# Another written-out order for the steps of two streams in a transformer block with routed experts

## The chip, the cores and the metric

The kernel runs on one core of a Trainium2 chip. Its metric is the device time of one execution in microseconds, the median of several runs. The engines are PE (TensorE, matrix products and transposes; its weight loads have a row of their own, PEld), DVE (VectorE), ACT (ScalarE), POOL (GpSimd) and SP (SyncE, which issues most DMAs).

## The reference

A batch of 8 sequences, each with 64 image tokens and 128 text tokens of width 192, goes through one block:

```
h = concat(patches(x) @ W + b, txt)
n = layernorm(h)
h = h + attn_block(n)        # n -> ln1 -> windowed attention (12 heads of 16, window 64)
                             #      and a linear "ssm" attention on the same ln1 output
                             # so = ln(ssm_out);  x2 = n + (ao + so) @ out_w + out_b
                             # attn_block = x2 + mlp(ln(x2))   (hidden width 768, gelu)
n = layernorm(h)
h = h + ffn_block(n)         # x = n + causal attention(ln1(n)) @ proj
                             # ffn_block = x + moe(ln2(x))
moe: logits = x @ w_g; top 2 of 8 experts, softmax of the two chosen logits,
     at most cap tokens of each expert; per expert gelu(x @ fc + b) @ pj + b
```

All of it is float32, but for the masks and the counting matrices.

## The kernel before, in words

The 8 sequences are 4 pairs. Two pairs at a time are in work, as streams x and y, each with its own PSUM half (`ps_x`, `ps_y`, four banks) and its own SBUF buffers. There are two turns (u = 0 and 1), and a turn of a stream is 63 steps: 40 of phase a (the attention, the ssm branch and the MLP) and 23 of phase f (the second attention up to the router's logits). A pair is three tiles of 128 tokens, and the 12 heads are three groups of four.

The steps, with the lines that show in the profile:

- `h0`: the patch embedding (PE, seven products of one bank), copied by ACT (L844).
- `ln0`, `ln1x`, `ln0x`: statistics on DVE (L1005, L1009), a power on POOL (L1347, L1350), two normalised outputs on DVE (L1024: `xhat`, then `xln`).
- `xT`: six transposes on PE (L510), scaled and shifted by ACT into `xnT` (L853).
- `qkv` (three groups): two products on PE; ACT writes the keys (L888) and the values (L844), DVE the queries (L1034). The third group's product waits for the first group's queries.
- `S`, `R`, `ST`, `V`: scores on PE, their row maxima on DVE (L1044 and L1046), the maxima transposed on PE (L645) and added to the queries on DVE (L1054); then the transposed scores, exponentials on ACT (L898), the product with the values on PE, its copy by ACT (L844) and the division on DVE (L1066 to L1074). A group's `S` waits for the group before to be reduced, a group's `ST` for the group before's copy.
- `aproj`, `sqkv`, `sST`, `sV`, `so`, `sox`, `soT`, `out`: the projection, the ssm branch, its norm and the output product.
- `lnm`, `lnmx`, `mT`, `m1`, `m2`: norm, packed transposes (L516), six hidden column blocks with gelu on ACT (L945), and the second product with the residual on DVE (L1125). The first `m2` waits for all six gelu blocks.
- `fproj`, `ln2`, `ln2x`, `x2T`, `logit`: projection, residual (L1130), norm, transposes, the router's product. POOL also forms the sum `hx_all` (L1371) and the copy `xh_all` (L1374) there.

What sets the order: each engine has one queue, and the queues of all four are written by one function, `all_turns`, which walks the string `WOVEN`. A letter x or y stands for the next step of that stream; an engine that has a part in that step gets its instructions there. Inside a queue nothing overtakes. Whichever stream reaches `logit` second (`first_to` reads this from the string; it is y) also runs the first choice of experts (`choose`, `ranks`, `find_slots`) on DVE and PE. SP's queue does not depend on the string. After the two turns the rest of the routing and the eight experts follow, the same in both kernels.

Of the kernel before, what the change touches and what calls it, by code (L numbers as in the profile page):

```python
# [88 lines left out]
def build(nc, d, out):  # L89
    ctx = ExitStack()  # L90
    with ctx:
# [228 lines left out]
        def named(ph, some):  # L320
# [8 lines left out]
                    + times(("fproj", "ln2", "ln2x", "x2T", "logit"), 1)))  # L329


        WOVEN = ("xxyyxyxxyxxxyxyxyxyxyxyxxyxxyxyxyxyxyxyxyxxyxyyyxyxyyxyxyxyxxxyx"
                 "xxyyxyyxyxyxxxyxyxyxyyyyxyxyyxyxyxyxyxyxxyxyxyxyyxxyyxxxyxxyyyxy"
                 "xyxyyxyxyxyxyxyxyxyxyxxyxxyxyxyxyxyxyxyxxyxyyyxyxyyxyxyxyxxxyxyx"
                 "yxxyyyxxyxyxxxyxyxyyyyxyxyyxyxyyxyxyxyxyxyxyxyxyyxxyxyyxyxyy")
        assert WOVEN.count("x") == WOVEN.count("y") == TURNS * len(turn_steps)

        def first_to(c, step):

            k = turn_steps.index(step)  # L340
            place = [[i for i, w in enumerate(WOVEN) if w == n][k] for n in "xy"]
            return place[c.index] == min(place)

        def all_turns(eng, parts):

            at = {w: iter([(u, *step) for u in range(TURNS) for step in turn_steps]) for w in "xy"}
            for w in WOVEN:
                u, ph, name, g = next(at[w])
# [1190 lines left out]
```

## Time and profile before

| | |
|---|---|
| median of 3 runs | 674.32 us (668.84 to 676.16) |
| the profiled execution | 675.05 us, its span 673.3 us |
| PE busy | 557.0 us (83%) |
| PEld, DVE, ACT, POOL busy | 367.5, 300.5, 179.8, 132.6 us |
| mean granted clock of PE | 0.88 of full speed |
| two turns of the streams | 0 to 486 us |
| rest of routing, scatter, experts, gather | 486 to 673 us |

The span lies between the first and the last instruction of the profiled execution; 1.75 us lie around it. The granted clock has two levels, 1.0 (2.4 GHz) and 0.5 (1.2 GHz); a number between them is a stretch that holds both. In timelines a row is: start in us, duration, engine, line, operation, out<-in, shape, count, and in brackets the engine's idle time just before and what ended it.

### The profile page before, as it was taken

The numbers are of one execution on the slowest core, as the hardware profiler recorded it, in microseconds if no ns is written. First come the engines' busy times: TensorE is split into PE (matmuls) and PEld (weight loads), VectorE is DVE, ScalarE is ACT, GpSimd is POOL, SyncE is SP. The second block draws the span as 40 slices with busy tenths as digits, with TensorE's granted clock in tenths as the row PEclk, the third lists the DMA queues.
The fourth block names the chain that finished last, engine by engine and source line by source line (L and its number), as shares of the span: only waits on it lengthen the run. The fifth ranks groups of instructions, "written<-read, shape, count | busy, mean of one in ns | idle before, by whom it ended". The sixth has DMA issues, their size and how long they took to land.

```text
span 673.3 us, 11596 instructions
## 1 busy us (share of the span) xinstructions
PE 557.0 (83%) x4952; PEld 367.5 (55%) x4952; DVE 300.5 (45%) x770; ACT 179.8 (27%) x283; POOL 132.6 (20%) x203
## 2 busy tenths in 40 slices
PE   6897988699997869989888799887603999999980
PEld 5554555566654656545456467544601666666650
DVE  1466576743666456465485453656330111111104
ACT  1423431123333213134220224233100322222220
POOL 5100011421100133100024231001251222222230
PEclk9799996799999669699677799999655999999995
DMA  8690000000000000000000002400012244444206
GB/s 234 165 341 3 2 1 2 1 0 1 1 2 2 13 12 19 19 2 1 2 7 25 7 0 54 100 3 1 1 47 68 72 121 112 120 118 119 80 23 216
DMA packets 39314, 35.66 MB, mean 53 GB/s; under 512 B 12790, under 2 KB 33501, under 8 KB 39263
## 3 DMA queue, kind: packets, MB, share of 16 engines
q1 hardware_dynamic: 36574, 29.59, 15.7%
q0 software_dynamic: 2688, 5.33, 2.6%
q8 instruction: 39, 0.64, 0.4%
q14 instruction: 13, 0.10, 0.0%
HBM read 23.08 MB, written 11.82 MB: 52 GB/s over the span
## 4 chain that ended last, share of the span: by engine, by line
PE 70%; DVE 16%; ACT 5%; DMA 3%; issue 3%; POOL 2%; DVEq 0%; POOLq 0%; SPq 0%; ACTq 0%
PE ps_y L499 36%; PE ps_x L499 31%; DVE negm_y L1046 2%; DVE negm_x L1046 2%; PE ps_x L516 1%; DVE xhat_x L1024 1%; DVE work_y L1100 1%; DVE g_work_x L1303 1%; DVE xhat_y L1024 1%; DMA xb_rows<-xh_all,r_sidx 1%; DVE work_x L1100 1%; PE ps_y L510 1%; POOL xb_rows L1379 1%; PE ps_x L510 1%; DVE st_y L1005 1%
## 5 line engine op out<-in xcount | busy, mean ns | idle before, releaser
L1286 DVE TENSOR_TENSOR work_y<-ps_y,b_pj 120x192 f32<-120x192 f32 x32 | 11.4, 358 | 125.0 <-PE ps_y L499 125.0
L499 PE MATMUL ps_y<-work_y 16*64 16x64 f32 (+5 forms) x960 | 38.8, 322 | 4.2 <-ACT OT_y L906 3.0
L499 PE MATMUL ps_x<-work_x 16*64 16x64 f32 (+5 forms) x960 | 38.8, 321 | 2.3 <-ACT OT_x L906 1.5
L975 ACT ACTIVATE work_x<-ps_x,b_fc 128x480 f32<-128x480 f32 x32 | 19.4, 658 | 75.6 <-PE ps_x L499 75.6
L499 PEld LDWEIGHTS ps_y<-work_y 16*64 16x64 f32 (+3 forms) x960 | 25.4, 164 | 22.0 <-issue 14.6
L499 PEld LDWEIGHTS ps_x<-work_x 16*64 16x64 f32 (+3 forms) x960 | 25.5, 164 | 19.5 <-issue 16.1
L1402 POOL TENSOR_TENSOR OT_x<-OT_x,rec_x 128x384 f32<-128x384 f32 x6 | 6.0, 995 | 151.2 <-DVE rec_x L1071 151.2
L1434 POOL DMA_INDIRECT home_rows<-work_y,home x32 | 32.0, 1001 | 8.5 <-issue 8.5
L499 PE MATMUL ps_y<-w_tok,work_x 128*120 128x192 f32 x192 | 32.0, 326 | 0.0
L499 PE MATMUL ps_y<-w_m,work_x 128*120 128x192 f32 x192 | 31.9, 326 | 0.0
L499 PEld LDWEIGHTS ps_y<-w_tok,work_x 128*120 128x120 f32 x192 | 31.0, 183 | 0.7 <-issue 0.7
L499 PEld LDWEIGHTS ps_y<-w_m,work_x 128*120 128x120 f32 x192 | 31.1, 183 | 0.0
L1379 POOL DMA_INDIRECT xb_rows<-xh_all,r_sidx x24 | 23.6, 985 | 32.2 <-DVE r_sidx L1206 19.1
L516 PE MATMUL ps_x<-identf,work_y 120*128 120x120 f32 x64 | 9.1, 290 | 24.6 <-DMA work_y<-xb_rows 24.6
L1432 POOL TENSOR_TENSOR pool_carrier<-eps 128x1 f32<-128x1 f32 x32 | 5.9, 186 | 101.0 <-DVE work_y L1286 100.3
L499 PE MATMUL ps_x<-g_work_y,w_fc 128*128 128x480 f32 (+1 forms) x64 | 24.2, 622 | 1.3 <-ACT g_work_y L933 1.3
L516 PEld LDWEIGHTS ps_x<-identf,work_y 120*128 120x128 f32 x64 | 7.2, 152 | 29.6 <-issue 29.6
L1348 POOL TENSOR_TENSOR ve_x<-mv_x,eps 128x3 f32<-128x3 f32 x10 | 1.9, 191 | 108.2 <-DVE mv_x L1009 108.2
L499 PE MATMUL ps_x<-g_work_y,w_m 128*128 128x480 f32 (+1 forms) x64 | 22.6, 597 | 0.0
L499 PE MATMUL ps_y<-work_y,V_y 64*32 64x192 f32 (+1 forms) x384 | 17.4, 376 | 5.2 <-DVE work_y L1100 3.5
L898 ACT ACTIVATE work_x<-ps_x 128x1792 f32<-128x1792 f32 x8 | 13.3, 1665 | 30.8 <-PE ps_x L499 30.8
L1066 DVE STREAM_TRANSPOSE rec_x<-OT_x 128x384 f32<-128x384 f32 x18 | 10.3, 574 | 25.0 <-ACT OT_x L844 14.3
(291 smaller groups left out, 1121.7 us busy)
## 6 DMA issues: line engine op xcount, KB each, us to landing
xb_rows<-hx_all SPq DMA_DIRECT2D x10, 289.5 KB, 5.9
work_y<-xb_rows SPq DMA_DIRECT2D x8, 361.9 KB, 5.7
home_rows<-hx_all SPq DMA_DIRECT2D x8, 288.0 KB, 5.9
w_m<-e_pj_dram SPq DMA_DIRECT2D x4, 576.0 KB, 4.5
w_tok<-e_pj_dram SPq DMA_DIRECT2D x4, 576.0 KB, 3.9
w_fc<-e_fc_dram SPq DMA_DIRECT2D x8, 144.0 KB, 2.3
w_m<-e_fc_dram SPq DMA_DIRECT2D x8, 144.0 KB, 2.3
work_x<-home_rows SPq DMA_DIRECT2D x2, 576.0 KB, 4.9
```

The costliest lines, as they stand in the source:

```text
L499: return pe.matmul(out_, lhsT, rhs, start=start, stop=stop, skip_group_check=skip)
L510: last = pe.transpose(tile_cols(c.ps[0:HALF, s, 0:COLS], t), c.xhat[:, t, s * HALF:(s + 1) * HALF], identf[:])
L516: return [pe.transpose(ps[:, s, at], rows[:, s * P // 2:s * P // 2 + P], identf[0:n, 0:n]) for s in range(2)]
L898: act.activation(c.PT[g % 2][:], c.ps[:, :, 0:W_FULL], ACT.Exp).then_inc(SEM[f"{c.n}_P"], 1)
L975: act.activation(heT[:, m, :], ps[:, 0:CAP], ACT.Gelu, bias=b_fc[j][:, m:m + 1]).then_inc(SEM[n + "he"], 1)
L1024: dve.tensor_scalar(c.norms[name].dst(t), c.norms[name].src(t), c.mv[:, t, 0:1], rs[:, t:t + 1], ALU.subtract, ALU.mult).then_inc(SEM[f"{c ...
L1046: dve.tensor_reduce(c.negm[:, 1:3, :, HD + g].rearrange("p t h -> p h t"), c.ps[:, :, IMG:W_Q].rearrange("p h (t k) -> p h t k", t=2), AX, ...
L1066: dve.transpose(c.rec[:], o).then_inc(SEM[f"{n}_div"], 1)
L1100: dve.tensor_tensor(c.PT[g % 2][:], c.ps[:, :, 0:W_FULL], keep01[:].unsqueeze(1).to_broadcast([P, GH, W_FULL]), ALU.mult)\
L1286: dve.tensor_tensor(ob[j][:, t, :], Y.ps[0:SLOTS, 2 + t % 2, 0:D], b_pj[j][0:SLOTS, :], ALU.add)\
L1379: pool.indirect_dma_start(out=xb_dram, out_offset=bass.IndirectOffsetOnAxis(ap=R.sidx[:, p, t, k:k + 1], axis=0), in_=xh_all[:, p, t, :], ...
L1434: pool.indirect_dma_start(out=home_dram, out_offset=bass.IndirectOffsetOnAxis(ap=home[j][:, t:t + 1], axis=0), in_=ob[j][:, t, :], in_offs ...
```

## The change

The string `WOVEN` is another one. The steps of each stream, their instructions, their waits and their buffers are the same; only the places change at which one stream's steps stand among the other's, on PE, DVE, ACT and POOL at once. SP's queue is the same.

```diff
-        WOVEN = ("xxyyxyxxyxxxyxyxyxyxyxyxxyxxyxyxyxyxyxyxyxxyxyyyxyxyyxyxyxyxxxyx"
-                 "xxyyxyyxyxyxxxyxyxyxyyyyxyxyyxyxyxyxyxyxxyxyxyxyyxxyyxxxyxxyyyxy"
-                 "xyxyyxyxyxyxyxyxyxyxyxxyxxyxyxyxyxyxyxyxxyxyyyxyxyyxyxyxyxxxyxyx"
-                 "yxxyyyxxyxyxxxyxyxyyyyxyxyyxyxyyxyxyxyxyxyxyxyxyyxxyxyyxyxyy")
+        WOVEN = ("xxxxyyxyxxyxyxyxyxyxyxyxxyxxyxyxyxyxyxyxyxxyxyyyxyxyyxyxyxyxxxyx"
+                 "xyxyxyyyxxyxyyxxyxxyyyyxyxyxyxyxyxyxyxyxxyxyxyxyyxxyyxxyxyxyyxxy"
+                 "yyxxyyxxyxyxyxyxyxyxyxyxxyxxyxyxyxyxyxyxyxxyxyyyxyxyyxyxyxyxxxyyxx"
+                 "xyxyyxyxyxyxxyyxxyyyyyxyxyxyxyyyxyxyxyxyyxyxyxyxyxxyxyyxyxy")
```

The places that matter most, as pieces of the difference of PE's queue (before is -, the change is +).

First, PE, the end of y's MLP (`m1`, then `m2`) and the start of x's phase f (`xT`, then `qkv`), in the first turn; the second turn has the same piece. `w_m` with `work_y` is y's `m1`, with `g_work_y` y's `m2`:

```order
-L499 MATMUL ps_y<-work_y,w_m 128x384 x8
-L510 MATMUL ps_x<-identf,xhat_x 96x128 x6
-L499 MATMUL ps_y<-work_y,w_m 128x384 x4
-L499 MATMUL ps_x<-xnT_x,w_qk_ffn 128x384 x2
-L499 MATMUL ps_x<-w_v_ffn,xnT_x 128x192 x2
+L499 MATMUL ps_y<-work_y,w_m 128x384 x12
+L510 MATMUL ps_x<-identf,xhat_x 96x128 x6
 L499 MATMUL ps_y<-w_m,g_work_y 128x192 x18
```

x's first `qkv` stood between y's `m1` and y's `m2`; now all three stand behind `m2`, and x's transposes are all that is left between the two. On ACT the scaling for x moves behind y's last two gelus, and on DVE x's first queries move behind y's statistics.

Second, PE, the end of the first turn (`b_tok`, `w_tok` with `xT_in` is `h0` of the second turn, `w_g` is `logit`, `w_proj_ffn` is `fproj`):

```order
 L510 MATMUL ps_x<-identf,xhat_x 96x128 x6
+L499 MATMUL ps_y<-work_y,V_y 32x128 x8
+L499 MATMUL ps_y<-work_y,V_y 32x192 x8
 L499 MATMUL ps_x<-w_g,xnT_x 128x8 x6
-L499 MATMUL ps_y<-work_y,V_y 32x128 x8
-L499 MATMUL ps_y<-work_y,V_y 32x192 x8
+L499 MATMUL ps_y<-w_proj_ffn,OT_y 128x192 x9
 L499 MATMUL ps_x<-b_tok,ones_row 128x192
 L499 MATMUL ps_x<-w_tok,xT_in_x 128x192 x6
-L499 MATMUL ps_y<-w_proj_ffn,OT_y 128x192 x9
 L510 MATMUL ps_y<-identf,xhat_y 96x128 x6
```

y's last `V` stands ahead of x's `logit`, and y's `fproj` ahead of x's `h0` rather than behind it. Further on, x's `xT` moves from ahead of y's `h0` to behind it, and on DVE and POOL x's `ln0` moves behind y's `ln2`.

Third, PE, the end of the second turn:

```order
+L499 MATMUL ps_y<-work_y,V_y 32x128 x8
+L499 MATMUL ps_y<-work_y,V_y 32x192 x8
 L499 MATMUL ps_x<-w_proj_ffn,OT_x 128x192 x9
-L499 MATMUL ps_y<-work_y,V_y 32x128 x8
-L499 MATMUL ps_y<-work_y,V_y 32x192 x8
 L499 MATMUL ps_y<-w_proj_ffn,OT_y 128x192 x9
 L510 MATMUL ps_x<-identf,xhat_x 96x128 x6
+L510 MATMUL ps_y<-identf,xhat_y 96x128 x6
 L499 MATMUL ps_x<-w_g,xnT_x 128x8 x6
-L510 MATMUL ps_y<-identf,xhat_y 96x128 x6
```

From the second turn's `S` on, y follows x by the same step (`ST` of x, `ST` of y, `V` of x, `V` of y) and no longer by one or two steps less. The two transposes now stand next to each other, with x's `logit` behind both.

## Rows read from the trace of the kernel before

**Rows 1.** The page: the chain that ended last, by engine.

```profile
PE 70%; DVE 16%; ACT 5%; DMA 3%; issue 3%; POOL 2%; DVEq 0%; POOLq 0%; SPq 0%; ACTq 0%
```

**Rows 2.** Timeline of the start, ACT and PE (start, us, engine, line, operation).

```profile
17.05 1.52 ACT L844 ACTIVATE mask_t_full<-ps_x 64x64 bf16<-64x64 f32 x6
17.28 1.13 PE L510 MATMUL ps_x<-identf,xhat_x 128*96 128x128 f32 x6 [1.31 <-DVE xhat_x L1024]
18.45 1.23 ACT L853 ACTIVATE xnT_x<-ps_x,affine 96x384 f32<-96x384 f32 x2
```

**Rows 3.** Timeline behind y's `m1`, first turn, PE and ACT.

```profile
161.98 1.56 PE L499 MATMUL ps_x<-xnT_x,w_qk_ffn 96*128 96x384 f32 x4
162.09 1.05 ACT L945 ACTIVATE g_work_y<-ps_y,b_m 128x384 f32<-128x384 f32 x2 [0.76 <-PE ps_y L499]
```

**Rows 4.** Stretch: us, busy PE, PEld, DVE, ACT, POOL, clock, DMA; `m1` to `S`, turn two.

```profile
398.65:418.98 20.33, 20.33 (x99) 14.13 (x97) 8.53 (x37) 7.45 (x15) 4.57 (x10) 1.00 0.11 30
```

**Rows 5.** Timeline of PE, from x's last transposes of the first turn.

```profile
222.52 1.54 PE L510 MATMUL ps_x<-identf,xhat_x 128*96 128x128 f32 x6 [1.18 <-DVE xhat_x L1024]
224.81 2.73 PE L499 MATMUL ps_x<-w_g,xnT_x 96*128 96x8 f32 x12 [0.76 <-ACT xnT_x L853]
227.47 1.90 PE L499 MATMUL ps_y<-work_y,V_y 128*32 128x128 f32 x32
...
233.89 3.09 PE L499 MATMUL ps_y<-w_proj_ffn,OT_y 128*128 128x192 f32 x18
241.37 1.67 PE L510 MATMUL ps_y<-identf,xhat_y 128*96 128x128 f32 x6 [4.39 <-DVE xhat_y L1024]
243.80 2.73 PE L499 MATMUL ps_y<-w_g,xnT_y 96*128 96x8 f32 x12 [0.76 <-ACT xnT_y L853]
...
247.80 1.00 PE L499 MATMUL ps_y<-b_tok,ones_row 1*128 1x192 f32 x2
...
252.74 2.08 PE L499 MATMUL ps_x<-xnT_x,w_qk_attn 96*128 96x384 f32 x4
```

**Rows 6.** The stretch behind x's transposes, columns as in rows 4.

```profile
246.40:252.74 6.34, 6.34 (x21) 5.50 (x22) 2.75 (x14) 1.25 (x2) 0.00 (x0) 0.50 0.00 0
```

**Rows 7.** Timeline of the second turn's scores and values, PE and DVE.

```profile
421.55 1.75 DVE L1046 TENSOR_REDUCE negm_x<-ps_x 128x8 f32<-128x1536 f32 x1
425.38 1.56 PE L499 MATMUL ps_y<-xnT_y,w_qk_ffn 96*128 96x384 f32 x4
427.43 1.46 PE L499 MATMUL ps_y<-xnT_y,w_qk_ffn 96*128 96x384 f32 x4
435.77 0.93 PE L499 MATMUL ps_y<-mask_full,identb 128*128 128x448 bf16 x4 [1.55 <-DVE negm_y L1046]
446.19 1.66 DVE L1054 SCALAR_TENSOR_TENSOR work_y<-work_y,q_rows,ps_y 128x384 f32<-128x384 f32 x3
452.85 0.93 PE L499 MATMUL ps_x<-mask_t_full,identb 128*128 128x448 bf16 x4
454.88 0.93 PE L499 MATMUL ps_y<-mask_t_full,identb 128*128 128x448 bf16 x4
458.76 1.13 PE L499 MATMUL ps_y<-g_work_y,V_y 128*32 128x128 f32 x32 [0.72 <-ACT g_work_y L898]
```

**Rows 8.** Timeline of the end of the second turn, PE and DVE.

```profile
465.69 1.13 PE L499 MATMUL ps_y<-work_y,V_y 128*32 128x128 f32 x32
468.94 1.46 DVE L1074 TENSOR_TENSOR OT_y<-OT_y,rec_y 128x384 f32<-128x384 f32 x1
470.46 5.83 PE L499 MATMUL ps_y<-w_proj_ffn,OT_y 128*128 128x192 f32 x18 [3.63 <-DVE OT_y L1074]
480.72 1.66 PE L510 MATMUL ps_y<-identf,xhat_y 128*96 128x128 f32 x6 [1.25 <-DVE xhat_y L1024]
```

**Rows 9.** The same steps in turns one and two, by stretch, columns as in rows 4.

```profile
81.80:99.40 17.60, 15.76 (x196) 9.30 (x196) 12.16 (x22) 6.29 (x11) 2.00 (x2) 1.00 0.01 2
319.30:341.00 21.70, 19.88 (x196) 11.08 (x196) 12.19 (x22) 6.33 (x11) 2.00 (x2) 0.76 0.01 2
```

More of the change, by code:

```diff
@@ L329, in build @@
                     + times(("fproj", "ln2", "ln2x", "x2T", "logit"), 1)))
-        WOVEN = ("xxyyxyxxyxxxyxyxyxyxyxyxxyxxyxyxyxyxyxyxyxxyxyyyxyxyyxyxyxyxxxyx"
-                 "xxyyxyyxyxyxxxyxyxyxyyyyxyxyyxyxyxyxyxyxxyxyxyxyyxxyyxxxyxxyyyxy"
-                 "xyxyyxyxyxyxyxyxyxyxyxxyxxyxyxyxyxyxyxyxxyxyyyxyxyyxyxyxyxxxyxyx"
-                 "yxxyyyxxyxyxxxyxyxyyyyxyxyyxyxyyxyxyxyxyxyxyxyxyyxxyxyyxyxyy")
+        WOVEN = ("xxxxyyxyxxyxyxyxyxyxyxyxxyxxyxyxyxyxyxyxyxxyxyyyxyxyyxyxyxyxxxyx"
+                 "xyxyxyyyxxyxyyxxyxxyyyyxyxyxyxyxyxyxyxyxxyxyxyxyyxxyyxxyxyxyyxxy"
+                 "yyxxyyxxyxyxyxyxyxyxyxxyxxyxyxyxyxyxyxyxxyxyyyxyxyyxyxyxyxxxyyxx"
+                 "xyxyyxyxyxyxxyyxxyyyyxyxyxyxyyyxyxyxyxyyxyxyxyxyxyxxyxyyxyxy")
         assert WOVEN.count("x") == WOVEN.count("y") == TURNS * len(turn_steps)
```

## The prediction

> **What bounds the kernel now.** I read the page's chain first, then PE's timeline over the two turns, then the granted clock by stretch. The chain puts 70% of the span on PE and 16% on DVE [rows 1]: PE works through its queue almost without a break, and the breaks are short waits for a reduction, a division or a normalised tile that comes just behind the product it follows. So the order matters only where it sets such a break, and a break is worth what PE stands still, plus what it does to PE's clock. The second part is not small: the same 196 products of the two turns take 17.60 us at 2.4 GHz and 21.70 us where part of the stretch has 1.2 GHz [rows 9], so one such spell costs 4.1 us with no other work done. Everything behind 486 us is the same work in the same order in both kernels; I let it move as a block with the end of the turns.
>
> I take each place in the string that moves something, at the clock the trace shows, and walk through it.
>
> **The start.** x's `xhat` no longer waits on DVE for y's statistics, so x's transposes could start up to 1.31 us earlier on PE [rows 2]. But ACT must lay out the masks before it scales them, without a pause: the last masks end at 17.05 + 1.52 = 18.57, and the scaling began at 18.45 already, the two overlapping a little [rows 2]. The first projection needs the scaling. Gain: 0. Bounds: 0.1 slower to 1.3 us faster (all of the break).
>
> **y's MLP, twice.** Today the last `m1` ends at 161.98 and x's first `qkv` covers the last two gelus, which run from 162.09 to 163.14 [rows 3]. In the stretch from y's `m1` to x's `S` PE has no break at all, 20.33 busy of 20.33 us [rows 4]. In the new order only x's six transposes stand between. They moved from inside `m1` to its end, so they are the cover: the gelus end 163.14 - 161.98 = 1.16 us after `m1`, the transposes fill about 0.7 (the row of six at 1.2 GHz has 1.54, [rows 5], about half of that at 2.4), and PE stands still for about 0.45, say 0.5 us. Behind it, the three `qkv` in a row need x's first queries before the third; on DVE these now stand behind y's residual and statistics. The third `qkv` starts two projections, 2 x 2.05 = 4.1 us, after `m2` (425.38 to 427.43, [rows 7]), and DVE is busy in only 8.53 us of the whole stretch [rows 4], so I let that cover hold. Twice 0.5: **+1.0 us**. Bounds: 0 (ACT is faster than that in time) to 2 x 1.2, if the transposes cover nothing.
>
> **Between the turns.** Three breaks stand here: 0.76 ahead of x's `logit`, 4.39 ahead of y's transposes, 0.76 ahead of y's `logit` [rows 5]. The new order, from the end of x's transposes at 223.95 (222.52 plus 1.43 to the product that can follow): y's `V` takes 1.84 (227.47 to the next product), to 225.8; x's `logit` 2.66, to 228.5, its scaled input long there. y's `fproj` needs the copy and the division behind `V`: in the second turn that takes 470.46 - 465.69 - 1.13 = 3.64 us, of which 0.9 is a slow L1074 (1.46, [rows 8]), so 2.75 here: 228.6. `fproj` at 1.2 GHz takes 5.83 [rows 8], mostly in the slow spell that covers this place today: to about 234.1. x's `h0` follows; y's transposes can start 4.39 after `fproj` as today, since DVE's and POOL's chain is the same and x's `ln0` now stands behind it: 238.5, against 241.37. `h0` at 2.4 GHz has 14 passes of the width of `fproj`'s 18, 14/18 x 3.09 = 2.4 us [rows 5], so PE is free at 236.6 and waits 1.9. From 238.5 on at 1.2 GHz, as today: transposes 1.67, break 0.76, y's `logit` and x's transposes together 247.80 - 243.80 = 4.00, y's `h0` 252.74 - 247.80 = 4.94 [rows 5]. The last of these, now x's transposes, ends at 249.9. Today y's `h0` hid ACT's scaling behind them; now nothing does, and PE waits another 0.76 before x's `qkv`: 250.65 against 252.74. **-2.1 us**. POOL's copy of y's `xhat` now runs ahead of x's power, but x's `xT` has y's `logit` and `h0` as cover, 7.5 us. Bounds: 0 (a wait on DVE behind x's moved statistics eats it) to -5.9 (all three breaks gone).
>
> Expert choosing on DVE sits at its old place behind y's `logit`; x's `xln` moved behind it and is not needed until x's `out`. The other pieces of the string move steps on engines that had nothing in between (x's `m1` around y's `sox`, and around y's `soT` in turn two): 0. There y's transposes at L510 come one `m1` later, and today's first turn has that order.
>
> **The second turn's phase f.** Counted from x's first `S` at 418.98 (0 below), all at 2.4 GHz, the stretch from there to the last `V` being at full clock today. An `S` or `ST` takes 2.03 (452.85 to 454.88), a `V` 1.06 of its 1.13 before the next can follow, with 0.72 of waiting for the exponential [rows 7]; the large reduction on DVE 1.75, with the small one ahead of it 2.1, the three additions L1054 1.66 [rows 7]. Three y projections run from 2.0 to 8.0. Then x and y alternate `S`, and DVE is the limit: x's second group is reduced by 12.25, y's first by 14.35, x's third by 16.6, y's second by 18.7; x's additions end at 20.4. y's last `S` had to wait for 18.7 (a break of 1.7), is reduced by 23.05, transposed, added by 25.4 (a break of 2.0 ahead of y's `ST`, with nothing of x left to put there). From y's first `ST` at 25.5: its `V` pair ends at 30.4, and each further group is 2 x 2.03 + 2 x 1.06 + 0.72 = 6.9, so y's last `V` starts at 43.3. Today it starts at 465.69 - 418.98 = 46.7: 3.4 ahead. That is given back in the tail. x's `fproj` has only y's `V` as cover for x's division: it starts at 45.9 after 1.6 of break, y's at 49.0. On DVE y's residual, then x's `xhat`, then y's statistics stand in a row, with POOL's sum (as under [rows 8]'s L1074) holding up `xhat`. With both `fproj` at 2.4 GHz (3.1 each, [rows 5]) y's transposes start at 58.4; with y's at 1.2 GHz, as today, at 60.5; with both, at 63.3. Behind that come transposes, x's `logit` and y's `logit`, 1.66 + 2.73 + 2.73 = 7.1 at 1.2 GHz, where today 1.66 + 0.76 + 2.73 = 5.2 do from 480.72 on [rows 5, 8], to 485.9, since x's `logit` stood in a break. The turns end at 65.5, 67.6 or 70.4, against 66.9 today. I take the middle, since today's breaks of this size also end in 1.2 GHz: **+0.7 us**. Bounds: -1.4 to +3.5.
>
> **Sum.** 0 + 1.0 - 2.1 + 0.7 = -0.4 us, against the profiled execution's 675.05 (span 673.3 and 1.75 around it), 674.65. That execution is 0.73 above the median of the runs, so against the median the forecast is 673.9.
>
> **The rivals.**
>
> *The clock stays up between the turns (faster).* Today y's transposes follow 4.39 us of standstill, and the stretch behind, up to x's `qkv`, has PE without a pause at 0.50 of full clock [rows 6]. In the new order the standstill is 1.9 us with `h0` ahead of it. If PE is then at 2.4 GHz, the pieces after 238.5 take 0.8 + 0.76 + 1.4 + 2.4 + 0.7 + 0.76 = 6.8 in place of 12.1 (the products halved, the waits for ACT kept), and x's first projection, 2.08 with most of it slow, another 0.6 less: -5.9. 673.9 - 5.9 = **668.0**. Against it: a break of 1.18 us, at 222.52 [rows 5], was enough for slow products elsewhere. The Trainium skill (TensorE: Matmul & The Clock Gate, Part 1) says that the throttled clock is the default and activity releases it, which speaks for a gain by this way wherever breaks are filled, and against the second turn's new breaks; the 0.50 behind the 4.39 us break agrees with it. Chance 0.13.
>
> *The new breaks in phase f pull the clock down (slower).* Ahead of y's last `S` and first `ST` the new order stands still 1.7 and 2.0 us, where the longest break today is 1.55 [rows 7] and the clock held. If PE falls to 1.2 GHz there, that is a spell like that of [rows 9], 4.1 us, and both `fproj` then run slow (+3.5 in place of +0.7): 673.9 + 4.1 + 2.8 = **680.8**. It decides from the moment the 1.7 and 2.0 us breaks, which lie only one `S`, one `ST` and one transpose of R apart, show 0.5 behind them instead of 1.0; at either of them alone I expect none. With the gain between the turns gone as well it would be 682.9. Chance 0.22.
>
> *It only shifts waits (nothing).* DVE sets the pace wherever the streams alternate, so breaks may come back elsewhere in the same size: 674.3, inside the forecast's own case. Together with the forecast: chance 0.65. Its own range is 670.0 to 677.8: below, the tail at its fast end (-2.1) and no break behind y's MLP (-1.0) with 0.8 for the median's own uncertainty; above, the tail at its slow end (+2.8) and 1.1 of the gain between the turns lost.
>
> **Numbers.** One per cent, 6.7 us, is about what a measurement can tell here, since three runs of one kernel lie 7.3 us apart. Faster means below 667.6: half of the first rival and a little more, 0.08. Slower means above 681.1: half of the second with the lost gain, and a tail, 0.15. The rest, 0.77, is within. The range 668 to 681.5 takes in both rivals' times.
>
> **What the new profile would show.** y's `m2` with a break of about 0.5 us for ACT L945 in both turns; y's transposes between the turns about 3 us earlier, with a break near 1.9 in place of 4.39; a break of 0.76 ahead of x's second-turn `qkv`; breaks of 1.7 and 2.0 in the second turn's scores; x's `fproj` waiting 1.6 and y's not at all; y's last transposes behind a break of about 4. I am wrong if phase f of the second turn shows 0.5 clock before its last `V`, if a break above 1 us appears at x's third `qkv` or its `xT`, or if the turns end more than 5 us off 486.

## The result

The changed kernel takes 663.17 us (median of 6 runs, 661.50 to 666.89) against 671.58 us for the kernel before beside it (668.44 to 676.16): ratio 0.985, 95% interval 0.981 to 0.990. The forecast was 673.9 us and no change, with a range from 668.0. The time fell out of the range on the fast side. A ratio here is taken over the runs within 1.5% of their kernel's fastest, medians over all of them, so the two can differ a little.

From the page of the changed kernel: the span, the busy times of the engines, the clock by slices, and the chain:

```profile
span 659.7 us, 11596 instructions
PE 544.0 (82%) x4952; PEld 356.9 (54%) x4952; DVE 299.8 (45%) x770; ACT 179.6 (27%) x283; POOL 132.4 (20%) x203
PEclk9899996799999969998867899879556999999995
PE 68%; DVE 17%; ACT 5%; DMA 3%; issue 3%; POOL 2%; DVEq 0%; POOLq 0%; SPq 0%; ACTq 0%
```

The chain is nearly the one of before [rows 1]. What moved is PE's busy time, 557.0 to 544.0, with the same 4952 products. The span fell by 13.6 and the busy time by 13.0, so PE stands still as long as before: 673.3 - 557.0 = 116.3 us then, 659.7 - 544.0 = 115.7 us now. **The gain is in how long a product takes, the clock, and hardly in the time that PE stands still.** (The two profiled executions lie 13.6 us apart, the medians 8.4; the reason is below. A second profile of the kernel before, of a faster execution, says the same: 550.7 us busy and 115.7 us standing still.)

Place by place, in us, read from the start of the same product in both timelines (the last row to the end of `logit`):

| from, to | before | after | |
|---|---|---|---|
| start, x's first `qkv` | 19.7 | 16.7 | `h0` at the other clock, y's above all |
| y's `m1` to x's `S`, turn one | 20.33 | 20.93 | a break of 0.35, and one of 0.21 |
| x's transposes to x's `qkv` of turn two | 30.22 | 25.06 | the piece between the turns |
| x's first `S` to its `R`, turn two | 19.09 | 14.01 | no change of order in here |
| y's `m1` to x's `S`, turn two | 20.33 | 20.93 | as in turn one |
| x's `S` to x's `fproj`, turn two | 43.6 | 49.1 | a spell at 1.2 GHz in the new kernel |
| x's `fproj` to y's `logit` | 23.3 | 18.6 | both `fproj` at 2.4 GHz |

The two that hold most of the gain are these; the stretches of the kernel before, then of the changed one (us, busy PE, PEld, DVE, ACT, POOL, then the clock):

```profile
222.52:252.74 30.22, 24.31 (x120) 20.21 (x121) 12.84 (x47) 5.11 (x9) 6.09 (x10) 0.63 0.05 14
260.24:279.33 19.09, 17.93 (x134) 11.00 (x133) 10.27 (x28) 3.77 (x7) 6.02 (x6) 0.69 0.10 32
```

```profile
220.28:245.34 25.06, 19.95 (x120) 16.39 (x120) 13.71 (x54) 5.39 (x10) 6.34 (x12) 0.80 0.05 16
252.32:266.33 14.01, 12.70 (x134) 7.68 (x133) 10.21 (x26) 3.76 (x8) 6.02 (x6) 1.00 0.13 44
```

In the first pair PE stood still 5.91 us before and 5.11 now: 0.8 of 5.16 us is break, 4.4 are the same 120 products running shorter. In the second pair the order is the same, and still 5.1 us are gone, all of it at the clock, 0.69 to 1.00. Against the second profile of the kernel before it would be 1.4 us, since this stretch took 15.45 us there.

The changed kernel's timeline of PE between the turns, to be laid beside [rows 5]:

```profile
220.28 1.22 PE L510 MATMUL ps_x<-identf,xhat_x 128*96 128x128 f32 x6 [1.18 <-DVE xhat_x L1024]
221.43 1.13 PE L499 MATMUL ps_y<-work_y,V_y 128*32 128x128 f32 x32
222.55 1.50 PE L499 MATMUL ps_x<-w_g,xnT_x 96*128 96x8 f32 x12
225.29 3.19 PE L499 MATMUL ps_y<-w_proj_ffn,OT_y 128*128 128x192 f32 x18 [1.24 <-DVE OT_y L1074]
228.42 0.59 PE L499 MATMUL ps_x<-b_tok,ones_row 1*128 1x192 f32 x2
228.93 2.22 PE L499 MATMUL ps_x<-w_tok,xT_in_x 128*128 128x192 f32 x12
232.91 1.23 PE L510 MATMUL ps_y<-identf,xhat_y 128*96 128x128 f32 x6 [1.76 <-DVE xhat_y L1024]
235.18 2.73 PE L499 MATMUL ps_y<-w_g,xnT_y 96*128 96x8 f32 x12 [1.05 <-ACT xnT_y L853]
238.19 1.00 PE L499 MATMUL ps_y<-b_tok,ones_row 1*128 1x192 f32 x2 [0.27 <-DVE logits L1219]
...
245.34 1.56 PE L499 MATMUL ps_x<-xnT_x,w_qk_attn 96*128 96x384 f32 x4 [0.79 <-ACT xnT_x L853]
```

y's `V` takes 1.13 where it took 1.90, x's `logit` 1.50 where it took 2.73: the slow spell that began at 223 us before is not there. The 4.39 us break is 1.76. The first product of x's `qkv` is at full clock again.

### The profile page after: what moved, and what is told of

It reads as the page before. It is cut to its first block, busy times and chain, and to the rows that moved or that the text cites. A ratio compares the mean times of both kernels' runs of the same rounds, so it can differ in the third digit from the quotient of the medians.

```text
span 659.7 us, 11596 instructions
## 1 busy us (share of the span) xinstructions
PE 544.0 (82%) x4952; PEld 356.9 (54%) x4952; DVE 299.8 (45%) x770; ACT 179.6 (27%) x283; POOL 132.4 (20%) x203
## 3 DMA queue, kind: packets, MB, share of 16 engines
HBM read 23.08 MB, written 11.82 MB: 53 GB/s over the span
## 4 chain that ended last, share of the span: by engine, by line
PE 68%; DVE 17%; ACT 5%; DMA 3%; issue 3%; POOL 2%; DVEq 0%; POOLq 0%; SPq 0%; ACTq 0%
PE ps_y L499 34%; PE ps_x L499 31%; DVE negm_x L1046 2%; DVE xhat_x L1024 2%; PE ps_x L516 1%; DVE negm_y L1046 1%; DVE work_y L1100 1%; DVE g_work_x L1303 1%; DVE xhat_y L1024 1%; DMA xb_rows<-xh_all,r_sidx 1%; DVE work_x L1100 1%; POOL xb_rows L1379 1%; ACT work_y L898 1%; PE ps_y L510 1%; ACT OT_x L844 1%
## 5 line engine op out<-in xcount | busy, mean ns | idle before, releaser
L499 PEld LDWEIGHTS ps_x<-work_x 16*64 16x64 f32 (+3 forms) x960 | 25.4, 164 | 19.7 <-issue 16.4
```

Source lines behind the costliest of these rows:

```text
L499: return pe.matmul(out_, lhsT, rhs, start=start, stop=stop, skip_group_check=skip)
```

## The experiments

The string falls into five pieces that can be exchanged alone: the start, y's MLP (twice), between the turns, the second turn's scores and tail. A few moves of y's norm steps (`sox`, `soT`, `lnmx`), which the prediction put at 0, belong to none of them; no kernel has them alone. Each kernel ran on one chip beside the kernel before. Two theories: **the clock** (closing certain breaks keeps PE at 2.4 GHz, and the gain is the spells at 1.2 GHz that no longer come) and **the place** (the gain is the time of the waits themselves).

### Each piece alone

Between the turns:

```diff
-                 "xxyyxyyxyxyxxxyxyxyxyyyyxyxyyxyxyxyxyxyxxyxyxyxyyxxyyxxxyxxyyyxy"
-                 "xyxyyxyxyxyxyxyxyxyxyxxyxxyxyxyxyxyxyxyxxyxyyyxyxyyxyxyxyxxxyxyx"
+                 "xxyyxyyxyxyxxxyxyxyxyyyyxyxyyxyxyxyxyxyxxyxyxyxyyxxyyxxyxyxyyxxy"
+                 "yyxxyyxxyxyxyxyxyxyxyxxyxxyxyxyxyxyxyxyxxyxyyyxyxyyxyxyxyxxxyxyx"
```

> The string of before with only the piece between the turns changed (x's logit to x's first qkv of turn two). Theory 1, the place and the clock: this piece carries most of the gain, y's transposes come 4 to 6 us earlier in the profile and y's fproj and x's h0 run at 2.4 GHz; median 5 to 7 us below before (ratio 0.990 to 0.993). Theory 2, the start carries a good part: no more than 3 us here (ratio 0.996 or more). Theory 3, the gain is luck of the clock's spells in a few runs: ratio 0.998 to 1.002 with both kernels in the same two groups of times.

Measured 665.53 us, before 673.85; ratio 0.989 (0.983 to 0.995). This piece carries most of the gain. In its profile y's transposes start 12.63 us after x's (18.85 before) and y's `fproj` takes 3.19 us, at 2.4 GHz, as the first theory said.

The scores and the tail:

```diff
-                 "yxxyyyxxyxyxxxyxyxyyyyxyxyyxyxyyxyxyxyxyxyxyxyxyyxxyxyyxyxyy")
+                 "yxxyyyxxyxyxxxyxyxyyyyxyxyyxyyyxyxyxyxyyxyxyxyxyxyxxyxyyxyxy")
```

> Only the second turn's phase f from x's first S on changed. My prediction's term: +0.7 us (-1.4 to +3.5) with breaks of 1.6 to 2.0 us. In the profile of the changed kernel a spell at 1.2 GHz lay inside the scores and cost 3 us, and the tail gained them back: so 0 (ratio 0.998 to 1.002). Rival: this piece brings 2 to 4 us, because the tail's projections keep 2.4 GHz (ratio 0.994 to 0.997).

Measured 674.32 us, ratio 1.0005 (0.996 to 1.005). My +0.7 is inside. In its profile x's `S` to `fproj` took 49.0 us (before 43.6) and the tail gave 4.7 of it back.

y's MLP:

```diff
-                 "xxyyxyyxyxyxxxyxyxyxyyyyxyxyyxyxyxyxyxyxxyxyxyxyyxxyyxxxyxxyyyxy"
+                 "xxyyxyyxyxyxyyxxyxxyyyyxyxyxyxyxyxyxyxyxxyxyxyxyyxxyyxxxyxxyyyxy"
-                 "yxxyyyxxyxyxxxyxyxyyyyxyxyyxyxyyxyxyxyxyxyxyxyxyyxxyxyyxyxyy")
+                 "yxxyyyxxyxyxxyyxxyyyyxyxyxyxyxyyxyxyxyxyxyxyxyxyyxxyxyyxyxyy")
```

> Only the piece at y's MLP changed, in both turns. By the profile of the changed kernel +0.6 us each, so +1.2 us (ratio 1.002) if nothing else follows; a ratio under 0.998 would mean that the piece shifts the spells of the clock behind it.

Measured 673.26 us, ratio 1.0006 (0.996 to 1.005). The breaks are there (20.92 and 20.93 us from `m1` to x's `S`, for 20.33), but 1.2 us is too little for this interval to show.

The start:

```diff
-        WOVEN = ("xxyyxyxxyxxxyxyxyxyxyxyxxyxxyxyxyxyxyxyxyxxyxyyyxyxyyxyxyxyxxxyx"
+        WOVEN = ("xxxxyyxyxxyxyxyxyxyxyxyxxyxxyxyxyxyxyxyxyxxyxyyyxyxyyxyxyxyxxxyx"
```

> Only the start changed (x's ln1x and ln0x ahead of y's ln0). Prediction's term: 0, since ACT lays out the masks first. The changed kernel's profile reached x's first S 2.9 us earlier. Theory 1: that was y's h0 at 2.4 GHz by chance of the clock, and the ratio is 0.999 to 1.001. Theory 2: the earlier transposes bring 1 to 3 us (ratio 0.996 to 0.998).

Measured 674.93 us, ratio 1.002 (0.998 to 1.007). Its profile reached x's `qkv` at 17.3 us, as early as the changed kernel, but so did the profile of e2_scores (17.1), whose start is the old one, and a second profile of the kernel before itself (17.4). So the 3 us at the start are no effect of the order; the term 0 stands.

### Which step between the turns

y's last `V` alone ahead of x's `logit`:

```diff
-                 "xxyyxyyxyxyxxxyxyxyxyyyyxyxyyxyxyxyxyxyxxyxyxyxyyxxyyxxxyxxyyyxy"
+                 "xxyyxyyxyxyxxxyxyxyxyyyyxyxyyxyxyxyxyxyxxyxyxyxyyxxyyxxyxxxyyyxy"
```

> Before with one step moved between the turns: y's last V ahead of x's logit, so that it fills the 0.76 us that PE waits for ACT. Theory 1, this small break is what tips the clock at 223 us: y's V, x's logit and h0 then run at 2.4 GHz, y's transposes come about 3 us earlier, and the ratio is 0.994 to 0.997. Theory 2, the gain needs y's projection ahead of x's h0 (the 4.39 us break): only the 0.76 us comes, ratio 0.998 to 1.000.

Measured 673.38 us against 672.59 (medians of 12 and 29 runs): nothing, though its profile shows y's projection earlier and the spell at 223 us gone. (One of the 12 runs took 656.43 us, less than any run of the changed kernel; it has no trace. Since the others lie over 1.5% above it, there is no ratio.) The break of 4.40 us ahead of y's transposes stayed, and the move opened another:

```profile
229.21 0.59 PE L499 MATMUL ps_x<-b_tok,ones_row 1*128 1x192 f32 x2 [1.32 <-DVE logits L1219]
239.27 1.67 PE L510 MATMUL ps_y<-identf,xhat_y 128*96 128x128 f32 x6 [4.40 <-DVE xhat_y L1024]
```

`h0` waits for DVE to copy the logits; y's `V` had hidden that.

The rest of the piece, with that step left out:

```diff
-                 "xxyyxyyxyxyxxxyxyxyxyyyyxyxyyxyxyxyxyxyxxyxyxyxyyxxyyxxxyxxyyyxy"
-                 "xyxyyxyxyxyxyxyxyxyxyxxyxxyxyxyxyxyxyxyxxyxyyyxyxyyxyxyxyxxxyxyx"
+                 "xxyyxyyxyxyxxxyxyxyxyyyyxyxyyxyxyxyxyxyxxyxyxyxyyxxyyxxxyyxyyxxy"
+                 "yyxxyyxxyxyxyxyxyxyxyxxyxxyxyxyxyxyxyxyxxyxyyyxyxyyxyxyxyxxxyxyx"
```

> The piece between the turns without that one step: x's logit stays ahead of y's last V, y's projection goes ahead of x's h0. Theory 1: the spell at 1.2 GHz at 223 us stays and the gain is about my walk's 2 us plus what the shorter break does behind, ratio 0.993 to 0.998. Theory 2: ratio as for the whole piece, 0.987 to 0.991.

Measured 666.80 us, ratio 0.9925 (0.989 to 0.996). So y's projection ahead of x's `h0`, with what follows it, is the larger part. In its profile the stretch from x's transposes to x's `qkv` gained nothing, 30.20 us against 30.22, with `fproj` slow at 6.13 us. The gain lies behind it: x's `S` to `R` took 14.0 us and not 19.1, and from there to y's `m1` it was 114.6 us and not 119.3.

### The clock alone, without moving a step

The kernel before with useless products in the 4.39 us break:

```diff
+            def keep_busy(ps, n):
+
+                for _ in range(n):
+                    mm(ps[:, 3, 0:W_Q], identb[:], mask["full"][:])
+
             def f_x2T(c, u, g):
+                if u == 0 and c.index == 1:
+                    keep_busy(X.ps, 18)
                 turn(c, "f2", u)
```

> Before, with 18 products of 448 columns without use put on PE into the 4.39 us break ahead of y's transposes between the turns (3.9 us at 2.4 GHz, written to a bank that holds nothing). Nothing else changes, the transposes can't start earlier. If the clock is the cause, the spells of 13.7 us at 240 and at 268 us go or shorten and the ratio is 0.988 to 0.994; if the place of the steps is the cause, the ratio is 1.000 to 1.002.

Measured 673.87 us against 672.59, ratio 0.997 (0.991 to 1.002): inconclusive. The profiled execution had 0.896 of full clock and a span of 663.6 us, with x's `S` to `R` at 14.0 us, and three of the 12 runs (665.3 to 665.4) lie below every run of the kernel before, as the clock theory wants it. But 7 of the 12 lay above 673.

The kernel before with 5 such products, 1.1 us, in the smaller break ahead of x's second `S` of turn two:

```diff
+                if u == 1 and c.phase == 0 and c.index == 0 and g == 1:
+                    for _ in range(5):
+                        mm(Y.ps[:, 2, 0:W_Q], identb[:], mask["full"][:])
```

> Before, with 5 products of 448 columns without use in the 1.16 us break ahead of x's second S of turn two, the break behind which before's profile shows 13.7 us at 1.2 GHz. If that break tips the clock, this spell goes: x's S to its maxima takes 14.0 us and not 19.1, and the median is 668 to 669 (ratio 0.993 to 0.996), all runs in the lower group of before's times. If the spell comes from what lies further back, between the turns, nothing changes: ratio 0.999 to 1.001, two groups of times.

Measured 666.40 us, before 674.59; ratio 0.991 (0.987 to 0.994). Nothing useful starts earlier ahead of the break; behind it the same products run in less time. The timeline of this kernel, then that of the kernel before:

```profile
264.32 1.11 PE L499 MATMUL ps_y<-mask_full,identb 128*128 128x448 bf16 x5
265.64 0.93 PE L499 MATMUL ps_x<-mask_win,identb 128*128 128x448 bf16 x4 [0.21 <-DVE negm_x L1049]
266.50 1.23 PE L499 MATMUL ps_x<-work_x 16*64 16x64 f32 x32
267.66 1.56 PE L499 MATMUL ps_y<-xnT_y,w_qk_attn 96*128 96x384 f32 x4
```

```profile
265.64 0.93 PE L499 MATMUL ps_x<-mask_win,identb 128*128 128x448 bf16 x4 [1.16 <-DVE negm_x L1046]
266.50 1.23 PE L499 MATMUL ps_x<-work_x 16*64 16x64 f32 x32
267.66 2.93 PE L499 MATMUL ps_y<-xnT_y,w_qk_attn 96*128 96x384 f32 x4
```

Up to 267.66 us the starts of the two agree to 0.02 us (0.07 in the first 20 us). Then y's projection takes 1.56 in one and 2.93 in the other. By stretch, this kernel first, the kernel before second:

```profile
267.90:282.00 14.10, 13.11 (x171) 7.65 (x174) 9.04 (x16) 3.63 (x5) 3.21 (x4) 1.00 0.09 30
322.00:334.00 12.00, 11.38 (x113) 6.81 (x111) 8.07 (x20) 4.20 (x9) 1.00 (x1) 1.00 0.00 1
```

```profile
267.90:282.00 14.10, 14.10 (x79) 8.28 (x83) 7.01 (x13) 2.00 (x4) 3.22 (x4) 0.52 0.08 29
322.00:334.00 12.00, 10.51 (x80) 4.99 (x80) 5.96 (x9) 1.64 (x3) 1.00 (x1) 0.57 0.00 1
```

171 products instead of 79 in the same 14.1 us. This is the mechanism shown by itself: filling one break of 1.16 us took away a spell worth 5 us, and with it, further on, another; that is why the median is lower than the 668 to 669 expected. But the break does not decide alone. In the changed kernel it stands too, not filled, and what follows is at full clock:

```profile
257.71 0.93 PE L499 MATMUL ps_x<-mask_win,identb 128*128 128x448 bf16 x4 [1.16 <-DVE negm_x L1046]
259.74 1.56 PE L499 MATMUL ps_y<-xnT_y,w_qk_attn 96*128 96x384 f32 x4
```

So what lies before the break counts as well.

The changed kernel with both kinds of filling (`keep_busy` as in e7_fill_break), and with the one behind the last ranks alone:

```diff
+                if u == 0 and c.index == 1:
+                    keep_busy(X.ps, 7)
...
+            keep_busy(Y.ps, 80)
             pe.wait_ge(SEM["ranked"], 2)
             turn_rows(0, 0)
```

> The changed kernel with products without use in two breaks: 7 ahead of y's transposes between the turns (1.5 of the 1.76 us break) and 80 behind the last ranks, where PE stands 25 us until the rows arrive. If standing still is what lowers the clock, the slow spell at 234 us goes (3 us) and the first expert's first product runs at 2.4 GHz (about 3 us): ratio 0.976 to 0.980 to before, some 5 us below the changed kernel. If not, 0.985 as the changed kernel.

```diff
+            for _ in range(80):
+                mm(Y.ps[:, 3, 0:W_Q], identb[:], mask["full"][:])
             pe.wait_ge(SEM["ranked"], 2)
```

> The changed kernel with the 80 products without use behind the last ranks alone. In the profile of the changed kernel PE is at 1.2 GHz for the first expert's rows and first product. Expected 3 us from that, ratio 0.980 to before; with no more than 1 us, the gain of the kernel with both fillings came from between the turns.

The first measured 657.51 us, ratio 0.977 (0.970 to 0.984), but 3 of its 7 times lay at 666 to 667, and its profile is of one of these. Of the spell at 234 us that profile lacks 2 us (23.08 from x's transposes to x's `qkv`, for 25.06). The second measured 664.72 us, ratio 0.987 (0.982 to 0.992): no gain. Its timeline says why:

```profile
478.56 17.11 PE L499 MATMUL ps_y<-mask_full,identb 128*128 128x448 bf16 x80
503.59 1.83 PE L516 MATMUL ps_x<-identf,work_y 120*128 120x120 f32 x8 [7.92 <-DMA work_y<-xb_rows]
```

The filling ended 7.9 us before the rows came, and the transposes were slow again (1.83, as without filling).

### The kernel before again

> The kernel before, once more, for a second profile of it. Ratio 0.997 to 1.003. Its times lie in groups near 668.5, 673 to 675 and 676 to 678. If this one is of the lower group, the profile is expected to lack a spell at 1.2 GHz that the first has (the one at 268 us by theory 1), with PE's standing time the same within 1 us.

Measured 669.21 us, ratio 0.998 (0.993 to 1.003). Its profiled execution has a span of 666.4 us, 6.9 less than the first one's, from the same program:

```profile
PE 550.7 (83%) x4952; PEld 361.2 (54%) x4952; DVE 300.2 (45%) x770; ACT 179.4 (27%) x283; POOL 132.3 (20%) x203
261.69:277.14 15.45, 14.22 (x134) 8.71 (x133) 10.20 (x26) 3.78 (x8) 6.01 (x6) 0.89 0.12 39
```

PE stands still 115.7 us, as before; the busy time is 6.3 less. x's `S` to `R` is 15.45 here, 19.09 in the other profile: the spell at 268 us is shorter, not gone as expected. Further on, from there to y's `m1`, it is 113.45 for 119.32. The standing time is the same, as expected.

### Pieces together

Between the turns, and scores and tail, without start and MLP:

```diff
-                 "xxyyxyyxyxyxxxyxyxyxyyyyxyxyyxyxyxyxyxyxxyxyxyxyyxxyyxxxyxxyyyxy"
-                 "xyxyyxyxyxyxyxyxyxyxyxxyxxyxyxyxyxyxyxyxxyxyyyxyxyyxyxyxyxxxyxyx"
-                 "yxxyyyxxyxyxxxyxyxyyyyxyxyyxyxyyxyxyxyxyxyxyxyxyyxxyxyyxyxyy")
+                 "xxyyxyyxyxyxxxyxyxyxyyyyxyxyyxyxyxyxyxyxxyxyxyxyyxxyyxxyxyxyyxxy"
+                 "yyxxyyxxyxyxyxyxyxyxyxxyxxyxyxyxyxyxyxyxxyxyyyxyxyyxyxyxyxxxyxyx"
+                 "yxxyyyxxyxyxxxyxyxyyyyxyxyyxyyyxyxyxyxyyxyxyxyxyxyxxyxyyxyxy")
```

> The pieces between the turns and in the second turn's scores together, without the start and the MLP pieces. Alone they gave 0.989 and 1.0005. If the pieces add up, 0.989; if the scores' piece pays only once the turn before keeps the clock (the changed kernel reached 0.985), 0.983 to 0.986.

Measured 657.34 us, ratio 0.9775 (0.971 to 0.984): better than either kernel. With the MLP piece added, which is the change without its start and without the moves of y's norm steps; the edit against the change:

```diff
-        WOVEN = ("xxxxyyxyxxyxyxyxyxyxyxyxxyxxyxyxyxyxyxyxyxxyxyyyxyxyyxyxyxyxxxyx"
-                 "xyxyxyyyxxyxyyxxyxxyyyyxyxyxyxyxyxyxyxyxxyxyxyxyyxxyyxxyxyxyyxxy"
-                 "yyxxyyxxyxyxyxyxyxyxyxxyxxyxyxyxyxyxyxyxxyxyyyxyxyyxyxyxyxxxyyxx"
-                 "xyxyyxyxyxyxxyyxxyyyyxyxyxyxyyyxyxyxyxyyxyxyxyxyxyxxyxyyxyxy")
+        WOVEN = ("xxyyxyxxyxxxyxyxyxyxyxyxxyxxyxyxyxyxyxyxyxxyxyyyxyxyyxyxyxyxxxyx"
+                 "xxyyxyyxyxyxyyxxyxxyyyyxyxyxyxyxyxyxyxyxxyxyxyxyyxxyyxxyxyxyyxxy"
+                 "yyxxyyxxyxyxyxyxyxyxyxxyxxyxyxyxyxyxyxyxxyxyyyxyxyyxyxyxyxxxyxyx"
+                 "yxxyyyxxyxyxxyyxxyyyyxyxyxyxyyyxyxyxyxyyxyxyxyxyxyxxyxyyxyxy")
```

> All pieces of the change but the start. Against the kernel of two pieces (0.9775) it has the MLP piece more. If that piece's breaks of 0.35 us cost only themselves and the gelu cover, it is 1.2 us slower (0.979 to 0.981); if they also move the later spells at 1.2 GHz, as the changed kernel's 3 us more in the scores suggest, it is where the changed kernel is (0.984 to 0.987).

Measured 664.37 us, ratio 0.987 (0.981 to 0.994). The kernel of two pieces, unchanged, run again on the same chip:

> The kernel of the two pieces again, on this chip beside the others: 0.975 to 0.981. At 0.985 or more, its lead over the changed kernel was luck.

Measured 658.39 us, ratio 0.978 (0.971 to 0.986). The lead repeats: with the MLP piece the median is 6 us higher, where its breaks are worth 1.2. From x's `S` to x's `fproj` in turn two, e13_no_start first, e16_two_again second:

```profile
409.55:456.38 46.83, 39.72 (x655) 22.18 (x655) 27.18 (x48) 17.55 (x21) 0.00 (x0) 0.96 0.15 35
409.56:455.13 45.57, 38.27 (x655) 21.76 (x655) 27.96 (x51) 17.82 (x21) 0.00 (x0) 1.00 0.19 45
```

That is 1.3 us of clock in this pair of executions, 2.5 us with the breaks. But the profile of e16_two_again is of one of its longer executions (663.11 us). That of e10_between_scores, the same program, is of a shorter one (656.76 us). The stretch from `R` to y's `m1` in turn two, where the order is the same in both kernels, e10_between_scores first, e13_no_start second:

```profile
271.59:382.90 111.31, 96.00 (x1123) 60.72 (x1124) 70.26 (x146) 30.75 (x46) 21.78 (x24) 0.91 0.02 7
270.88:388.63 117.75, 100.26 (x1123) 63.34 (x1123) 70.16 (x146) 30.72 (x46) 21.73 (x24) 0.87 0.02 6
```

That is 6.4 us. In e16_two_again it was 117.99 us, so it is the execution that differs and not the order of this stretch. Of the 18 runs with the two pieces (six of them with the filling below) twelve lie at 654 to 660 us and six at 663 to 665. The 18 runs with the MLP piece besides (e13_no_start, the changed kernel, and its filled form below) lie at 661.5 to 667. So what the MLP piece costs is the lower group (e8_after_fill, with this piece and its two fillings, has it back in four of seven runs); why is not shown.

And the 5 products, with the same edit as in e9_fill_slots, in the two-piece kernel and in the changed one:

> The two pieces together, with the 5 products without use in the 1.16 us break of turn two. In before they took away 13.7 us of 1.2 GHz behind that break. With the piece between the turns the clock was at 2.4 GHz there already, so no more than 0 to 1 us (0.976 to 0.979). If it gains 3 us or more, the break was still tipping spells further back.

> The changed kernel with the same 5 products. Same reasoning: 0.984 to 0.987 as without them; if they make it slower by over 1 us, a filled break can also shift the later spells to a worse place.

Measured 656.77 us, ratio 0.978 (0.971 to 0.985), and 664.11 us, ratio 0.987 (0.981 to 0.994): nothing in either. In these kernels no slow spell followed that break, and filling it paid nothing.

The profiled executions side by side, from the pages (standing still is span minus busy time of PE):

| kernel | span | PE busy | PE standing | clock |
|---|---|---|---|---|
| before, first profile | 673.3 | 557.0 | 116.3 | 0.879 |
| before, second profile | 666.4 | 550.7 | 115.7 | 0.889 |
| e9, 5 products in one break | 664.3 | 548.7 | 115.6 | 0.894 |
| e2, scores alone | 676.2 | 561.9 | 114.3 | 0.871 |
| e1, between the turns alone | 667.4 | 552.3 | 115.1 | 0.889 |
| the change | 659.7 | 544.0 | 115.7 | 0.895 |
| e10, two pieces | 654.9 | 543.3 | 111.6 | 0.902 |

(The busy time of e9 holds the 1.1 us of filling.) And three stretches over all the profiles, in us; between the turns means from x's last transposes of turn one to x's first `qkv` of turn two:

| profiles | between the turns | x's first `S` to `R` | `R` to y's `m1` |
|---|---|---|---|
| old order there: before, e2, e4 | 30.2 to 30.3 | 19.1 | 119.3 to 119.4 |
| old order there: before again (e12) | 29.4 | 15.45 | 113.5 |
| old order there: e3 | 29.3 | 15.45 | 118.0 |
| y's `V` first alone, e5 | 26.5 | 19.1 | 119.4 |
| y's `fproj` first alone, e6 | 30.2 | 14.0 | 114.6 |
| both: the change, e1, e11, e13 to e16 | 25.1 | 14.0 | 117.6 to 118.0 |
| both: e10 | 28.6 | 14.0 | 111.3 |
| both, break between the turns filled, e8 | 23.1 | 14.0 | 118.1 |
| old order, break between the turns filled, e7 | 28.2 | 14.0 | 113.6 |
| old order, break of turn two filled, e9 | 30.2 | 14.0 | 114.4 |

The middle column follows the kernel: 14.0 wherever y's projection stands ahead of x's `h0` or one of the two breaks is filled, 15.45 or 19.1 elsewhere. The two others differ between executions of one program also in the new order (e10 and e16 are one program).

## Why the prediction was wrong

**The start: right.** x's transposes came at 13.29 us and PE then waited 2.25 for ACT, which scaled right behind the masks, as said:

```profile
13.29 1.13 PE L510 MATMUL ps_x<-identf,xhat_x 128*96 128x128 f32 x6 [0.38 <-DVE xhat_x L1024]
13.99 1.52 ACT L844 ACTIVATE mask_t_full<-ps_x 64x64 bf16<-64x64 f32 x6
16.67 2.93 PE L499 MATMUL ps_x<-xnT_x,w_qk_attn 96*128 96x384 f32 x4 [2.25 <-ACT xnT_x L853]
```

**y's MLP: the mechanism right, the size wrong in company.** 0.35 of break and 0.21 at x's `S`, 0.6 a turn where I had 0.5:

```profile
158.55 0.86 PE L510 MATMUL ps_x<-identf,xhat_x 128*96 128x128 f32 x6
159.75 6.12 PE L499 MATMUL ps_y<-w_m,g_work_y 128*128 128x192 f32 x36 [0.35 <-ACT g_work_y L945]
```

Alone it costs nothing that can be measured; beside the other two pieces it costs 6 us, since the runs at 654 to 660 us no longer come. Why is not shown.

**Between the turns: this is the step that failed.** The walk had y's transposes' break at 1.9 (1.76 measured), the new one at x's `qkv` at 0.76 (0.79), the chain `fproj` to transposes at 4.39. It missed 1.24 ahead of y's `fproj`: with `V` and `logit` at 2.4 GHz they cover less of the division. The error is the sentence that `fproj` runs "mostly in the slow spell that covers this place today". I carried the spells of one trace over to another order as if they were tied to the place. The term was -2.1; in the profile it is -5.2 up to x's `qkv`. The spell at 268 us, behind all that I had looked at and priced at nothing, went as well: -5.1 in the next 19 us, or -1.4 against the second profile of the kernel before.

What decides whether the spell at 223 us comes is not shown. It is not the 0.76 us wait that y's `V` now fills: in the first profile of the kernel before x's transposes, which stand ahead of that wait, are slow already (1.54 for 1.22). Nor is it the 1.18 us break ahead of them alone, which the changed kernel has too. And in one profile of the two-piece kernel (e10_between_scores), with the order of the change, the spell came all the same:

```profile
222.05 1.58 PE L510 MATMUL ps_x<-identf,xhat_x 128*96 128x128 f32 x6 [1.18 <-DVE xhat_x L1024]
223.56 1.90 PE L499 MATMUL ps_y<-work_y,V_y 128*32 128x128 f32 x32
...
228.19 5.55 PE L499 MATMUL ps_y<-w_proj_ffn,OT_y 128*128 128x192 f32 x18
```

There the stretch took 28.56 us, close to the 28.1 of my walk (222.52 to 250.65). So the walk was right for an execution with this spell, and seven of eight profiles with the new order and no filling in this stretch are without it. Even the one with it had 14.0 us from x's `S` to `R`.

**The rival "the clock stays up" had the right mechanism and too low a chance (0.13) and price.** It counted the spell at 240 us only, and that one stayed, shorter (0.59 of full clock from 232.9 to 245.3). The spells at 223 and 268 us went instead. Its gain, 674.3 to 668.0, is 6.3 us; measured are 8.4.

**The scores and the tail: right, by luck in part.** From x's first `S` to the end of y's `logit` I had 67.6 us against 66.9; measured 472.56 - 404.90 = 67.7. The breaks came nearly as walked (1.55, 1.76, 1.33 and 3.21 for 1.7, 2.0, 1.6 and about 4; the 1.47 ahead of x's transposes I had not counted out):

```profile
423.56 0.93 PE L499 MATMUL ps_y<-mask_full,identb 128*128 128x448 bf16 x4 [1.55 <-DVE negm_y L1046]
432.14 1.67 PE L499 MATMUL ps_y<-mask_t_full,identb 128*128 128x448 bf16 x4 [1.76 <-DVE work_y L1054]
453.95 3.19 PE L499 MATMUL ps_x<-w_proj_ffn,OT_x 128*128 128x192 f32 x18 [1.33 <-DVE OT_x L1074]
465.97 1.67 PE L510 MATMUL ps_y<-identf,xhat_y 128*96 128x128 f32 x6 [3.21 <-DVE xhat_y L1024]
```

The slower rival happened too: from 425 us on products are slow for some 10 us (1.67 for the masks that take 0.93). It cost about 3 us (x's `fproj` starts 49.05 us after x's `S`, for 45.9 in the walk), not 4.1, and the tail then ran at 2.4 GHz, which I had not joined to it. The agreement to 0.1 us is two misses that cancel. Two of my own signs of being wrong showed: this spell, ahead of the last `V`, and turns that end 13 us off 486.

**The comparison with one execution.** The sum was made against 675.05 us, one of the slower executions of the kernel before. Its 91 runs beside the experiments lie between 666.8 and 678.0 us, 32 of them under 670 and none between 670 and 671.9, so a gap between two single profiles (13.6 us here) can be far from that of the medians (8.4).

It stays open what decides in which group of times an execution falls, what in the new order between the turns takes away the spell in x's `S` to `R`, and why the MLP piece costs so much beside the other two.

## What to carry to other kernels

Where PE's queue is full of short waits, read its standing time and its busy time apart before and after: if the same products are busy for less time, the order worked through the clock. Do not price a change with the slow spells of the old trace at their old places; price it at 2.4 GHz and take the spells as a spread of several us both ways. A cheap test of whether a break matters is to fill it with a few products without use, and pieces of a hand-written order are worth trying apart: two of these five gave 2.2%, all of them 1.5%. Where one program's times fall into groups, see which group each profile belongs to before comparing two of them.

## What was not expected of the hardware

- Five products without use, 1.1 us in a break of 1.16 us, took the kernel to a median of 666.4 us, against 674.6 us of the kernel before beside it (ratio 0.991). The next 14.1 us ran at 1.00 of full clock and not at 0.52.
- The same program shows times in groups, near 668.5 and from 672 to 678 us, with mean clocks of 0.889 and 0.873 to 0.879, and PE standing still the same 116 us in both.
- At the start, y's `h0` ran its 12 passes in 4.17 us in the first profile of the kernel before and in 2.22 us in the second, of the same program. The Trainium skill (TensorE: Matmul & The Clock Gate, Part 1) says that the point at which the clock rises differs from execution to execution, since what the chip watches does not start anew with the kernel; these two numbers agree with it.
- 17.1 us of filling at the end did nothing: behind 7.9 us of standing still the next products were at 1.2 GHz (eight transposes in 1.83 us, as without filling).
